# The first edge loop of a graph network kernel, by pairs of groups with single-buffered stages

## What was changed

Groups are taken in pairs (index p, slot q of four). psZ, psM, psB, Z, O and E hold one pair, with no second copy; R and psE keep two halves. TensorE signals `fore_done` once after z(p) and msg(p-1), and `rear_done` once after back(p-2) and pick(p-3). ScalarE's relu, the scan, the copy O and the selection E become one instruction per pair; the one-hots and the additions to aggT stay one per group. Gathers, window and weight loads are released per pair.

```diff
-AHEAD = 5
-HOT = 2
+PPI = GPI // 2
+AHEAD = 3
+HOT = 1
...
-                psZ = ps("psZ", [P, 2, GE])
-                psM = ps("psM", [P, 2, GE])
-                psB = ps("psB", [P, 2, GE])
+                psZ = ps("psZ", [P, HALF])
+                psM = ps("psM", [P, HALF])
+                psB = ps("psB", [P, HALF])
                 psE = ps("psE", [P, 2, GE])
...
+                        def z(i, q):
+
+                            p = PPI * i + q
+                            if there(p - 1):
+                                pe.wait_ge(relu_done, p)
+                            pe.wait_ge(gathered[q], 16 * 2 * GT * (i + 1))
+                            for u in range(2):
...
+                                ins = nc.tensor.matmul(psZ[:, a:a + GE], Qw[:, s, :], oh[:, s, :], start=False, stop=True)
+                            return ins
+
+                        def msg(p):
+                            pe.wait_ge(relu_done, p + 1)
+                            if there(p - 1):
+                                pe.wait_ge(scanned, p + 1)
...
+                        def back(p, r):
+                            pe.wait_ge(scanned, p + 2)
+                            if there(p - 1):
+                                pe.wait_ge(picks_ready, p)
...
+                        def pick(p):
+
+                            pe.wait_ge(picks_ready, p + 1)
+                            if there(p - 1):
+                                pe.wait_ge(added, 2 * p)
...
+                        def step(i, q):
+                            p = PPI * i + q
+                            ins = z(i, q)
+                            if there(p - 1):
+                                ins = msg(p - 1)
+                            ins.then_inc(fore_done, 1)
+                            if there(p - 2):
+                                ins = back(p - 2, q % 2)
+                                if there(p - 3):
+                                    ins = pick(p - 3)
+                                ins.then_inc(rear_done, 1)
...
+                        def step(i, q):
+                            p = PPI * i + q
+                            act.wait_ge(fore_done, p + 1)
+                            nc.scalar.activation(Z[:, :], psZ[:, :], ACT.Relu, bias=b1c[:, 0:1]).then_inc(relu_done, 1)
...
+                        def scan(i, q):
+                            p, r = PPI * i + q, q % 2
+                            dve.wait_ge(masks_loaded[q], 16 * (i + 1))
+                            dve.wait_ge(fore_done, p + 2)
+                            dve.wait_ge(scanned, p + 1)
+                            if there(p - 2):
+                                dve.wait_ge(rear_done, p - 1)
+                            nc.vector.tensor_tensor_scan(R[:, r, :], mk[:, q, :], psM[:, :],
+                                                         R[:, 1 - r, HALF - 1:HALF], ALU.add, ALU.max).then_inc(scanned, 1)
...
+                        def step(i, q):
...
+                                onehot(i + (q + HOT) // PPI, (q + HOT) % PPI)
...
+                                indices(i + (q + AHEAD) // PPI, (q + AHEAD) % PPI)
+                            if there(p - 1):
+                                scan(i - (q == 0), (q + PPI - 1) % PPI)
+                            if there(p - 2):
+                                picks(p - 2)
+                            if there(p - 3):
+                                add(p - 3)
```

More of the change, by code:

```diff
@@ L40, in gnn @@
     NGRP = ITERS * GPI
+    NPAIR = NGRP // 2
     NB, _, _ = basis.shape
@@ L101, in sweep @@
     def sweep(eng, step):
-        for s in range(GPI):
-            step(0, s)
+        for q in range(PPI):
+            step(0, q)
         with eng.Fori(1, ITERS - 1) as i:
[L106 to L109, removed]
+            for q in range(PPI):
+                step(i, q)
+        for q in range(PPI):
+            step(ITERS - 1, q)
     def marks_memory(work):
@@ L402, in gnn @@
         idx_ready = sem("idx_ready")
-        gathered = [sem(f"gathered{n}") for n in range(GPI)]
-        qwin_loaded = [sem(f"qwin_loaded{n}") for n in range(GPI)]
+        gathered = [sem(f"gathered{n}") for n in range(PPI)]
+        qwin_loaded = [sem(f"qwin_loaded{n}") for n in range(PPI)]
         places_loaded = [sem(f"places_loaded{n}") for n in range(GPI // 2)]
@@ L408, in gnn @@
         onehot_ready = sem("onehot_ready")
-        z_done = sem("z_done")
+        fore_done = sem("fore_done")
         relu_done = sem("relu_done")
-        msg_done = sem("msg_done")
         scanned = sem("scanned")
-        back_done = sem("back_done")
+        rear_done = sem("rear_done")
         picks_ready = sem("picks_ready")
-        picked = sem("picked")
         added = sem("added")
@@ L427, in gnn @@
         edge_sems = [tail_loaded, place_ready, consts_loaded, w1c_loaded, agg_zeroed, idx_ready, *gathered, *qwin_loaded, *places_loaded,
-                     *masks_loaded, *wgt_loaded, onehot_ready, z_done, relu_done, msg_done, scanned, back_done,
-                     picks_ready, picked, added]
+                     *masks_loaded, *wgt_loaded, onehot_ready, fore_done, relu_done, scanned, rear_done,
+                     picks_ready, added]
         def clear(sems):
@@ L447, in max_edges @@
                 oh = sb("oh", [WQ + 1, GPI, GE], fp32)
[L448 to L451, removed]
+                Z = sb("Z", [P, HALF], fp32)
+                R = sb("R", [P, 2, HALF], fp32)
+                O = sb("O", [P, HALF], fp32)
+                E = sb("E", [P, 2 * GT, W], fp32)
                 pl = sb("pl", [WQ, GPI // 2, HALF], bf16)
@@ L472, in max_edges @@
                     m = marks_memory(work[:, :])
-                    qrow = [flat(Z[:, :, :])[:, 0:CW], flat(O[:, :, :])[:, 0:CW]]
-                    psQ = [flat(psM[:, :, :]), flat(psB[:, :, :])]
+                    qrow = [Z[:, 0:CW], O[:, 0:CW]]
+                    psQ = [psM, psB]
                 with nc.Block() as block:
@@ L501, in _ @@
                             sp.wait_ge(marks_stored, 32)
[L503 to L507, removed]
+                        def step(i, q):
+                            p = PPI * i + q
+                            if there(p - PPI):
+                                sp.wait_ge(fore_done, p - PPI + 1)
                             sp.nop(nofuse=True)
[L509 to L525, removed]
@@ new lines, in step @@
+                            for u in range(2):
+                                r0 = sp.value_load(win[0:1, bass.ds(2 * p + u, 1)], min_val=0, max_val=NP)
+                                sp.dma_start(Qw[0:W, 2 * q + u, :], q_tab[bass.ds(r0, W), :]).then_inc(qwin_loaded[q], 16)
+                                if wide:
+                                    r1 = sp.value_load(tail[0:1, bass.ds(2 * p + u, 1)], min_val=0, max_val=NP)
+                                    sp.dma_start(Qw[W:WQ, 2 * q + u, :], q_tab[bass.ds(r1, 1), :]).then_inc(qwin_loaded[q], 16)
@@ new lines, in step @@
+                            sp.dma_start(oh[WQ:WQ + 1, 2 * q:2 * q + 2, :].rearrange("p a e -> p (a e)"),
+                                         row(w)[:, bass.ds(p * HALF, HALF)]).then_inc(wgt_loaded[q], 16)
+                            if there(p - PPI):
+                                sp.wait_ge(scanned, p - PPI + 2)
+                                sp.nop(nofuse=True)
+                            sp.dma_start(pl[:, q, :], marks[0, bass.ds(p * HALF, HALF)].partition_broadcast(WQ)
+                                         ).then_inc(places_loaded[q], 16)
@@ L526, in _ @@
+                            sp.dma_start(mk[:, q, :], marks[1, bass.ds(p * HALF, HALF)].partition_broadcast(P)
+                                         ).then_inc(masks_loaded[q], 16)
                         sweep(sp, step)
@@ L533, in _ @@
                             pool.memset(zrow[:, :], 0.0).then_inc(pad_zeroed, 1)
-                        def step(i, s):
-                            k = GPI * i + s
-                            pool.wait_ge(idx_ready, k + 1)
+                        def step(i, q):
+                            p = PPI * i + q
+                            pool.wait_ge(idx_ready, p + 1)
                             pool.nop(nofuse=True)
-                            if there(k - GPI):
-                                pool.wait_ge(z_done, k - GPI + 1)
+                            if there(p - PPI):
+                                pool.wait_ge(fore_done, p - PPI + 1)
                                 pool.nop(nofuse=True)
[L542 to L545, removed]
+                            for s in range(2 * q, 2 * q + 2):
+                                for j in range(GT):
+                                    pool.indirect_dma_start(G[:, s, j, :], None, p_tab,
+                                                            bass.IndirectOffsetOnAxis(ap=idxs[:, s, j:j + 1], axis=0)
+                                                            ).then_inc(gathered[q], 16)
```

(135 more changed lines are left out.)

23 lines of the change are left out of this document (1 added, 22 removed).

## The computation

```python
h = relu(layernorm(x))
msg_in = concatenate([h[src], h[dst], w[:, None]], axis=1)
msg = relu(msg_in @ W1 + b1) @ W2 + b2
agg = segment_max(msg, dst, num_segments=n)     # 0 where a node has no edge
x = x + relu(concatenate([h, agg], axis=1) @ U1 + c1) @ U2 + c2
# second layer: per-relation projections, summed over the edges, relu, added to x
```

## Baseline

| | |
|---|---|
| median of 3 runs | 10822.45 us (10819.56 to 10837.96) |
| profiled execution, its own time | 10715.39 us |
| its span | 10713.5 us |
| TensorE matmul busy | 6851.7 us (64%) |
| GpSimd busy | 6253.1 us (58%) |
| VectorE busy | 4179.3 us (39%) |
| ScalarE busy | 972.0 us (9%) |
| mean granted TensorE clock | 0.738 |

### Profiler output for the unedited kernel

The page is one execution under the profiler, slowest core; times in us unless marked ns, Lnnn a source line. Parts: engine busy times, 40 slices in busy tenths (PEclk is TensorE's granted clock), DMA queues, the critical chain, the costliest instruction groups (busy, mean ns, idle before and its releaser), DMA issues. The chain is left out here.

```text
span 10713.5 us, 121075 instructions
## 1 busy us (share of the span) xinstructions
PE 6851.7 (64%) x29274; PEld 5007.3 (47%) x29274; DVE 4179.3 (39%) x8208; ACT 972.0 (9%) x1807; POOL 6253.1 (58%) x6283
## 2 busy tenths in 40 slices
PE   5777777677777677776775555555555555555555
PEld 4444444444444444444444445444444444444544
DVE  4444444444444444444452333333333333333333
ACT  2001011011010010011120000000000000000001
POOL 3555555555555555555526666666666666666664
PEclk7777777777777777777786677777777777777677
DMA  5222222222222222222231111111111111111112
GB/s 148 73 75 73 74 73 74 71 74 74 74 74 73 73 74 72 73 74 73 72 85 40 39 40 42 40 40 40 40 40 40 40 41 40 38 43 40 40 42 56
DMA packets 424873, 644.68 MB, mean 60 GB/s; under 512 B 128466, under 2 KB 244890, under 8 KB 424196
## 3 DMA queue, kind: packets, MB, share of 16 engines
q0 software_dynamic: 200704, 411.44, 14.0%
q1 hardware_dynamic: 211348, 226.21, 7.1%
q10 hardware_dynamic: 12768, 6.42, 0.2%
HBM read 615.44 MB, written 28.13 MB: 60 GB/s over the span
## 5 line engine op out<-in xcount | busy, mean ns | idle before, releaser
L543 POOL DMA_INDIRECT G<-p_tab,idxs x3136 | 2985.9, 952 | 2329.8 <-DVE idxs L650 1348.9
L1082 POOL DMA_INDIRECT hT<-h_tab,idxs x3136 | 3265.9, 1041 | 1842.8 <-issue 907.8
L1099 PE MATMUL psA<-S,hT 128*128 128x256 f32 x6272 | 2082.9, 490 | 1796.6 <-issue 894.1
L1099 PEld LDWEIGHTS psA<-S,hT 128*128 128x128 f32 x6272 | 1455.5, 244 | 2115.8 <-issue 1082.4
L667 DVE TENSOR_TENSOR_SCAN R<-mk,R,psM 128x512 f32<-128x512 bf16 x784 | 998.2, 1273 | 1687.0 <-issue 785.5
L581 PE MATMUL psM<-Z,w 128*128 128x512 f32 x1568 | 1129.6, 811 | 816.0 <-ACT Z L638 724.1
L1179 DVE TENSOR_TENSOR aggT<-psV,aggT 128x64 f32 x784 | 175.7, 224 | 3290.4 <-remote 1949.4
L597 PE MATMUL psE<-E,O 128*128 128x64 f32 x6272 | 1038.1, 322 | 429.9 <-DVE E L678 314.5
L1109 PEld LDWEIGHTS psV<-A,V 128*128 128x128 f32 x6272 | 1001.1, 230 | 583.2 <-ACT A L1127 300.1
L1109 PE MATMUL psV<-A,V 128*128 128x64 f32 x6272 | 964.3, 307 | 448.4 <-ACT A L1127 257.1
L597 PEld LDWEIGHTS psE<-E,O 128*128 128x128 f32 x6272 | 989.4, 240 | 502.5 <-DVE E L678 354.1
(11 more groups left out here) (84 smaller groups left out, 2520.9 us busy)
## 6 DMA issues: line engine op xcount, KB each, us to landing
mk<-marks SPq DMA_DIRECT2D x392, 256.0 KB
G<-p_tab,idxs POOLq DMA_INDIRECT x3136
pl<-marks SPq DMA_DIRECT2D x392, 128.0 KB
hT<-h_tab,idxs POOLq DMA_INDIRECT x3136
Qw<-q_tab SPq DMA_DIRECT2D x784, 32.0 KB
xa<-in_x SPq DMA_DIRECT2D x14, 448.0 KB, 5.0
p_tab<-pr SPq DMA_DIRECT2D x14, 448.0 KB, 3.3
oh<-in_w SPq DMA_DIRECT2D x392, 4.0 KB
```

The source lines that it names most:

```text
L543: pool.indirect_dma_start(G[:, s, j, :], None, p_tab, bass.IndirectOffsetOnAxis(ap=idxs[:, s, j:j + 1], axis=0)).then_inc(gathered[s], 16)
L1082: pool.indirect_dma_start(G[:, s, j, :], None, h2_tab, bass.IndirectOffsetOnAxis(ap=idxs[:, s, j:j + 1], axis=0)).then_inc(l1_gathered[s], 16)
L1099: ins = nc.tensor.matmul(psA[:, b, 0:NB * W], G[:, s, j, :], S[:, b, j, :, :].rearrange("p b w -> p (b w)"), start=j == 0, stop=j == GT - 1)
```

## Timing with the edit

Change in run time: +1.8%.

| | before | after |
|---|---|---|
| median of 4 runs | 10821.01 us (10803.75 to 10837.96) | 11011.83 us (10983.18 to 11026.64) |
| ratio to before, 95% interval | | 1.0177 (1.0149 to 1.0205) |
| profiled execution, its span | 10713.5 us | 11024.8 us |
| mean granted TensorE clock | 0.738 | 0.716 |
| VectorE instructions counted as busy | 8208 | 6640 |

What follows compares the result with a forecast made beforehand. Late signals in the round trip between TensorE and its consumers were taken to set the 13.5 us pair; at 11.5 us, 2.0 us x 392 = 780 us less gave 10040 us, between 9500 and 11400 us.

Steps and rivals of the forecast that it cites:

- What bounds the loop: First edge loop: no engine fills a pair's 13.5 us; the round trip between TensorE and its consumers sets the period.
- GpSimd's 9.8 us per pair: First edge loop: GpSimd needs 1.23 us per gather, 9.8 us per pair, the floor under any gain.
- signals that arrive late when many are sent in quick succession: TensorE's signals to its consumers in the first edge loop: sending two per pair for eight should mostly remove the lateness.
- the 2.0 us per pair: First edge loop: pair expected to fall from 13.5 to 11.5 us, 2.0 us x 392 = 780 us less.
- Fewer, larger instructions on VectorE and ScalarE: First edge loop: the change halves the count of VectorE's and ScalarE's larger instructions; no separate saving was given.
- The single bank as a full stop: One bank pair per stage: next psZ waits for the whole pair's relu, about 1.3 us; psB and psE work fills the gap.
- The strongest way to a slower kernel: Delay per hand-over whatever the signal count, plus single-bank full stops: 15 us per pair, 11410 us; slower overall had chance 0.38.

## Afterwards

### Why the prediction was wrong

The prediction was 10040 us, 780 us less; the measured time is 11011.83 us, 191 us more. A pair of groups took 14.08 us where 11.5 had been expected and the kernel before took 13.48 us.

**What bounds the loop: half right.** It was said that no engine fills the 13.5 us of a pair, that TensorE's word reaches ScalarE and VectorE late, and that GpSimd's 9.8 us per pair is the floor under any gain. All three are in the runs. With one gather in four and GpSimd kept as busy by fills, a pair took 9.90 us. What was read wrongly is why the word comes late. One row was also read for more than it says: of ScalarE's 3601.8 us idle the trace put 620.3 down to the matmuls into psZ and 2553.9 to no releaser that it could name. That these too were waits for TensorE follows from the code, in which the relu waits for nothing else.

**The step that failed: "signals that arrive late when many are sent in quick succession", and with it the 2.0 us per pair that fewer signals were to save.** Fewer signals saved nothing in any run. Merging eight signals per pair to four, with the double banks kept, made the kernel 1.0% slower (10926.35 us; ratio 1.0056 to 1.015); giving the changed kernel four signals for two left it at 11082.85 us, 1.0232 times before (1.0184 to 1.028) against 1.0177 (1.0149 to 1.0205). The signals are late when GpSimd has been issuing gathers back to back for some microseconds: with one gather in four they are on time in either kernel (from the end of the signalling matmul to the next relu 0.04 to 0.05 us on average, for 2.45 to 3.42 with all gathers), and both take the same, 8221.0 and 8218.87 us. That is the main cause of the outcome: the hold-up that comes with the gathers, 4.2 us of the changed kernel's 14.08 us per pair above the 9.9 that GpSimd's time alone gives, was not removed. The signals did come late less often after the change (30% over 1 us for 63%), and the pair still got longer. The Trainium skill, "TensorE: Matmul & The Clock Gate", section "The cost: per-tile semaphore tail", fits 26.3 ns to each increment that the matmuls of packed tiles make; carried over to this kernel, six fewer per pair would be an estimate of 62 us in 392 pairs. No run here shows even that as a gain.

The trace before pointed to it. Late and prompt signals could have been sorted by what else ran: without a gather in the 1.5 us before, 57 signals had a mean delay under 0.11 us; with gathers, 482 at the full clock had 4.65 us and 161 at the half clock 0.68 us. By the age of the stretch of gathers the sorting is sharper: 4 of 124 late in its first 3 us, all 296 after 6 us. The prediction looked at one late signal and took the busiest sender for the cause. The records of TensorE's matmuls also hid that TensorE itself is held up: in the changed kernel matmuls that follow each other after 0.43 us (full clock) or 0.85 us (half) start 1.5 to 2.1 us apart. The Trainium skill, "Perfetto Trace Analysis", section "Tensor Engine Instruction (MATMUL, LD_WEIGHTS)", says that the profiler estimates a matmul's end and that the signal follows PSUM's acknowledgement; a late signal may so be a matmul that really ended late. The traces agree in so far as relus began 9.1 us (kernel before, at 3011.56 us) and 4.9 us (changed kernel, at 3026.34 us) after the ends that the records give; that the matmuls ended late is not shown by itself.

**Fewer, larger instructions on VectorE and ScalarE: done, and worth nothing.** The counts of busy instructions fell by 19% and 22% over the whole kernel, and the pair got no shorter.

**The single bank as a full stop: not the cost that was feared.** The strongest way to a slower kernel was said to be a delay that belongs to each hand-over, whatever the number of signals, with a full stop in every pair by the single banks: 15 us per pair, 11410 us. The first half held, though the delay comes with the gathers. As to the full stop, z waited little for the relu (41.1 us of 4000 before its transposes), since TensorE had psB and psE work to put there, as the prediction expected. The relu of a pair took 1.11 us, for about 1.3 expected. The bank that was waited for is psB's, for which no wait was forecast: 745.6 us of 4000 before the transposes of back. It took the place of other waits: before TensorE's matmuls of the loop the idle time is 1141 us of 4000 in the kernel before and 1196 us in the changed one. With one gather in four, single banks and double cost the same to 0.05 us per pair (6.93 and 6.88 us).

**The 1.8%.** A pair is 0.60 us longer, 0.48 us of it GpSimd waiting for indices (4.13 us for 3.66). How it divides between the edits is open: merging the signals alone, with double banks, cost 1.0%, but with single banks taking the merging back won nothing (1.0232 for 1.0177), and the pairs, the single banks and the release of buffers per pair were not tried one by one. What the traces show is the pattern. From 700 to 5000 us the changed kernel's gathers come sixteen at a stretch with 8.24 us between stretches; in the kernel before, 222 of 262 stretches have eight or twelve, with 4.48 us between. Part of the longer wait is VectorE's way back to the indices: from its restart after an idle time of over 2 us to the index copy that lets the gathers go on it takes 4.02 us on average, for 1.76 us in the kernel before. That its work of pair size, done before it writes indices, is the reason is argued, not shown. VectorE in the changed kernel, after one hold-up, which ended at 3026.18 us:

```profile
3027.32 0.68 DVE L686 TENSOR_TENSOR E<-lane,relL 128x512 f32<-128x512 f32 x1
...
3029.03 0.23 DVE L698 TENSOR_TENSOR aggT<-psE,aggT 128x64 f32 x1 [0.89 <-DVE aggT L698]
...
3029.64 0.88 DVE L667 TENSOR_SCALAR oh<-pl,place 64x512 f32<-64x512 bf16 x2 [0.38 <-issue]
...
3030.44 0.16 DVE L658 COPY idxs<-idx 128x8 int32 x1
```

From its restart at 3026.18 to the index copy at 3030.44 are 4.26 us, and the gathers wait 8.46 us in all. Writing indices one pair earlier, at the same place in VectorE's order, did not help (10992.72 us). Indices ahead of the copy O in that order were not tried.

### What to carry to other kernels

Before a change to how often an engine signals, sort its late signals by what other engines and queues were doing at that moment. Where a suspect runs and the delay stays away, as with many of the 161 signals at the half clock here, ask how long it had been running. To learn what a delay costs, thin out the suspect and then put its engine time back with idle work: here 14.08, 6.93 and 9.90 us per pair told the gathers' side effect from GpSimd's time. And when two structures take the same time without the suspect, their difference with it is more likely a matter of how they fall in with it than of their own cost.

### What the runs showed of the hardware

Gathers issued by GpSimd back to back, 1.25 us apart, hold up other engines, after some delay. In the changed kernel TensorE ran for about 10 us into a stretch of sixteen gathers that began at 3002.79 us before its matmuls came 1.5 to 2.1 us apart (0.43 at the full clock, 0.85 at the half elsewhere); SyncE took 5.83 us to issue two loads that take 1.82 us outside such a stretch; VectorE's and ScalarE's instructions, once started, kept their length. On SyncE register moves were slowed as well, which move no data of a tile. Here are the moves ahead of the Qw loads, from 1000 to 2500 us, min, median and max in ns, in the changed kernel and in the changed kernel with one gather in four:

```profile
L511 SPq MOVE Qw<-q_tab x213: 2/38/1478, 1008.7 to 2499.7; - x107
```

```profile
L511 SPq MOVE Qw<-q_tab x433: 5/38/143, 1000.0 to 2496.9; - x145
```

Of all SyncE's register instructions in those 1500 us, 391 of 1600 took over 0.6 us (median of these 0.70 us) in the changed kernel and 338 of 1761 in the kernel before; with one gather in four, with or without the fills, none did in either. The register instructions of ScalarE, VectorE and GpSimd stayed under 0.2 us in the kernel before and in the changed one. Gathers at about 4.9 us apart, with fills between, did nothing of the kind. Which part of a gather does it (its descriptors, the rows that land, the supply of instructions) was not tried. The Trainium skill, "SBUF — State Buffer", section "SBUF: two separate sides", holds that the engines' ports and the DMA side are apart, so that a transfer cannot slow a compute instruction. The lengths of VectorE's instructions agree with it (O took 1219 ns on average with all gathers and 1218 with one in four); the spacing of TensorE's matmuls does not speak against it, as no run shows that SBUF is where TensorE waits, and SyncE's register moves were slowed too.

The hold-up also costs the clock. The changed kernel in steps of 1.5 us: length, then busy time of PE, PEld, DVE, ACT and POOL, then the granted clock, DMA share and GB/s:

```profile
3011.00:3012.50 1.50, 1.50 (x9) 0.95 (x8) 0.00 (x0) 0.00 (x0) 1.20 (x2) 1.00 0.24 60
3012.50:3014.00 1.50, 1.03 (x3) 0.18 (x2) 0.00 (x0) 0.00 (x0) 1.20 (x2) 1.00 0.34 93
3014.00:3015.50 1.50, 0.15 (x1) 0.13 (x1) 0.00 (x0) 0.00 (x0) 1.15 (x2) 1.00 0.17 46
3015.50:3017.00 1.50, 0.63 (x2) 0.28 (x1) 0.00 (x0) 0.00 (x0) 0.94 (x1) 0.62 0.15 44
3017.00:3018.50 1.50, 1.06 (x2) 0.29 (x1) 0.00 (x0) 0.00 (x0) 1.19 (x2) 0.50 0.19 44
```

TensorE's busy time fell to 0.15 us of 1.5 us while the clock stood at full; then the clock went to half, 1.2 GHz, and stayed there up to 3039.5 us. With one gather in four TensorE was 99% busy and had 0.99 of 2.4 GHz.
